# A decoder layer in 16 batches: jobs of each engine written out in an order of their own, constant rows stacked by transfers, the mean as an addend

**Profile.** The page is one execution under the profiler, slowest core; times in us unless marked ns, Lnnn a source line. Parts: engine busy times, 40 slices in busy tenths (PEclk is TensorE's granted clock), DMA queues, the critical chain, the costliest instruction groups (busy, mean ns, idle before and its releaser), DMA issues. The chain is left out here.

```text
span 692.6 us, 15721 instructions
## 1 busy us (share of the span) xinstructions
PE 601.2 (87%) x5195; PEld 475.9 (69%) x5242; DVE 529.2 (76%) x1367; ACT 354.1 (51%) x1078; POOL 411.7 (59%) x466
## 2 busy tenths in 40 slices
PE   1777688989999999999999999999999999967562
PEld 1665466777777777778777777777777777646451
DVE  5957285879797888888897979797979797874632
ACT  1112546456565656474747565656565565544120
POOL 3711344746566757675767575767777776665333
PEclk9769899999999999999999999999999999989686
DMA  7141707070614352343435251607080807010000
GB/s 178 46 137 33 223 2 211 15 200 27 187 41 144 83 159 84 121 121 111 129 107 132 85 154 61 179 30 210 4 235 0 239 0 217 11 43 2 16 15 31
DMA packets 54011, 69.68 MB, mean 101 GB/s; under 512 B 7241, under 2 KB 50640, under 8 KB 50898
## 3 DMA queue, kind: packets, MB, share of 16 engines
q1 hardware_dynamic: 50156, 68.71, 34.0%
q10 hardware_dynamic: 3814, 0.46, 0.5%
HBM read 39.52 MB, written 29.36 MB: 99 GB/s over the span
## 5 line engine op out<-in xcount | busy, mean ns | idle before, releaser
L875 DVE TENSOR_REDUCE negmax<-max_bank 128x2 f32<-128x512 f32 (+1 forms) x192 | 123.7, 683 | 23.9 <-PE max_bank L1543 19.6
L580 POOL TENSOR_SCALAR part<-qk_rest 128x512 bf16<-128x512 f32 x32 | 21.1, 659 | 115.7 <-DVE qk_rest L832 90.4
L1135 ACT ACTIVATE wqkv_in<-prob_bank 128x512 f32<-128x512 f32 x96 | 55.4, 599 | 25.6 <-PE prob_bank L1454 25.4
L643 POOL TENSOR_TENSOR latprob<-latprob,latinv 128x512 f32<-128x512 f32 x16 | 16.7, 1042 | 85.3 <-DVE latinv L897 85.3
L1135 ACT ACTIVATE wg<-prob_bank 128x512 f32<-128x512 f32 x96 | 53.8, 597 | 4.4 <-PE heads_bank L1476 2.7
L1454 PE MATMUL prob_bank<-qs,ks 99*128 99x256 bf16 x256 | 50.1, 279 | 4.0 <-DMA qs<-negmaxT 2.8
L1549 PE MATMUL max_bank<-ks,qs 96*128 96x256 bf16 x256 | 49.6, 275 | 4.5 <-issue 3.2
L1257 ACT ACTIVATE latprob<-dense_bank,latmax 128x64 f32<-128x64 f32 x128 | 38.1, 323 | 28.5 <-DVE latmax L862 28.5
L591 POOL TENSOR_SCALAR wtmp<-wout_in,norm_moments,norm_inv 128x256 f32<-128x256 f32 x32 | 40.9, 1284 | 12.0 <-issue 12.0
L1155 ACT ACTIVATE part<-dense_bank,qkb 128x256 bf16<-128x256 f32 x64 | 26.8, 470 | 40.3 <-PE dense_bank L1358 40.3
L1358 PE MATMUL dense_bank<-xT_hi,wqk_hi 128*128 128x256 f32 x128 | 40.7, 318 | 7.2 <-DVE xT_lo L808 5.6
(11 more groups left out here) (275 smaller groups left out, 2173.0 us busy)
## 6 DMA issues: line engine op xcount, KB each, us to landing
stack_dram<-part SPq DMA_DIRECT2D x32, 384.0 KB, 3.3
qs<-stack_dram SPq DMA_DIRECT2D x16, 768.0 KB, 5.4
ks<-stack_dram SPq DMA_DIRECT2D x16, 768.0 KB, 8.1
stack_dram<-part SPq DMA_DIRECT2D x32, 256.0 KB, 2.5
x_in<-in_x_dram SPq DMA_DIRECT2D x16, 256.0 KB, 8.1
stack_dram<-part SPq DMA_DIRECT2D x32, 128.0 KB, 2.0
x_res<-in_x_dram SPq DMA_DIRECT2D x16, 256.0 KB, 8.1
out_dram<-wtmp SPq DMA_DIRECT2D x16, 256.0 KB, 2.2
```

Source lines behind the costliest of these rows:

```text
L580: pool.tensor_scalar(part[1][:, o], qk_rest[:, o], 0.0, 1.0, ALU.add, ALU.mult).then_inc(parts23, 1)
L875: dve.tensor_reduce(dst, src, AX_X, ALU.max, negate=True).then_inc(max_read, 1)
L1135: act.activation(dst, src, ACT.Exp, scale=LOCAL_SCALE).then_inc(exp_done, 1)
```

**Timings so far.**

| | before |
|---|---|
| time, median of 3 | 695.08 us |
| profiled execution | 694.29 us |
| its span | 692.6 us |
| PE busy | 601.2 us (87%) |
| DVE busy | 529.2 us (76%) |
| POOL busy | 411.7 us (59%) |
| ACT busy | 354.1 us (51%) |
| mean granted clock of TensorE | 0.951 |

**Reference program.**

```python
# layernorm(x) = (x - mean) / sqrt(var + 1e-5) over the features
local  = windowed_softmax(q @ k.T / 4) @ v            # 16 heads of 16, keys before the query only, up to 128 back
remote = softmax(rq @ rk.T / 4, earlier chunks) @ rv @ rout_w + rout_b
gate   = sigmoid(local @ gl_w + remote @ gr_w)        # one for each head
x = layernorm(x + (gate * local + (1 - gate) * remote) @ out_w + out_b)
q, k, v = norm(x) @ Wq + bq, norm(ctx) @ Wk + bk, norm(ctx) @ Wv + bv
x = layernorm(x + softmax(q @ k.T / 16) @ v @ Wo + bo)
x = layernorm(x + clip((x @ sign(w).T) * scale + bias, -100, 100))
```

**Patch.** It has four parts. First, the helper that leaves out batches that don't exist is gone: each engine gets `opening()` and `closing()`, in which the jobs ahead of the loop and behind it are written out one by one, in an order of their own on each engine, and the loop's `turn` has a new order with larger distances between the jobs of one batch (the feed-forward product is at distance 6 where it was 4). The loop runs turns 8 to 15 on TensorE, GpSimd and ScalarE, 7 to 14 on VectorE, 10 to 15 on SyncE. The order of jobs over the three dense banks changes with it. Second, the constant rows of the stacks (3 rows of 16 x 256 elements in each of four) are copied by transfers in place of VectorE. Third, the setup of bias rows, remote weights and output weights is three jobs where it was one. Fourth, GpSimd's normalising adds minus the mean, which ScalarE computes beside the inverse root, in place of subtracting the mean.

```diff
 
-DENSE = (("latents", 1), ("x1T", 3), ("v1", 1), ("crossq", 3), ("latscores", 1), ("u", 3), ("cross", 3),
-         ("remote1", 2), ("latprobT", 1), ("crossT", 3), ("latout", 1), ("xT", 0), ("ffnT", 4), ("q", 0),
-         ("ctxT", 2), ("heads0", 2), ("heads1", 2), ("crossout", 3), ("maxT", 1), ("k", 0), ("ffn", 4),
-         ("mixT", 2), ("v0", 0), ("attn", 2), ("remote0", 1))
+DENSE = (("ffnT", 6), ("attn", 4), ("crossT", 5), ("ffn", 6), ("ctxT", 4), ("crossout", 5), ("x1T", 4),
+         ("latout", 3), ("crossq", 4), ("latents", 1), ("maxT", 2), ("v0", 1), ("remote0", 3), ("u", 4),
+         ("heads0", 3), ("v1", 1), ("heads1", 3), ("xT", 0), ("remote1", 3), ("q", 0), ("k", 0), ("latprobT", 2),
+         ("latscores", 1), ("cross", 4), ("mixT", 3))
...
-def turns(eng, turn, longest):
-
-
-    start = longest + 2
-    stop = start + (B - start) // 2 * 2
-    for i in range(0, start):
-        turn(Turn(i, i % 2))
+def turns(eng, turn, start, stop):
+
+
     with eng.Fori(start, stop - 1, 2) as i:
         turn(Turn(i, start % 2))
         turn(Turn(i + 1, (start + 1) % 2))
-    for i in range(stop, B + longest):
-        turn(Turn(i, i % 2))
...
+            def set_edges(q):
+
+                if q.first:
+                    sp.wait_ge(consts_ready, EDGE_STEPS)
+                    for n in range(2):
+                        for o, stack in enumerate((qs, ks)):
+                            sp.dma_start(stack[n][SR:ROWS, :, :], edge[SR:ROWS, o, :].unsqueeze(1).to_broadcast(
+                                [ROWS - SR, H, S])).then_inc(edges_in, 16)
...
             def turn(T):
-                load_context(T.at(2))
                 load_x(T.at(0))
-                load_residual(T.at(1))
-                move_maxima(T.at(1))
-                store_output(T.at(6))
+                load_context(T.at(3))
+                store_output(T.at(8))
+                load_residual(T.at(2))
+                store_parts(T.at(1), 1, PARTS)
+                load_stacks(T.at(1))
+                move_maxima(T.at(2))
                 store_parts(T.at(0), 0, 1)
-                store_parts(T.at(0), 1, PARTS)
-                load_stacks(T.at(0))
-                move_bias_rows(T.at(0))
-
-            turns(sp, turn, 6)
+
...
-                    pool.tensor_scalar(dst[:, k, 0:width], src[:, k, 0:width], norm.moments[:, k, 0:1],
-                                       norm.inv[:, 0, k:k + 1], ALU.subtract, ALU.mult).then_inc(inc, 1)
-
-            @per_batch
+                    pool.tensor_scalar(dst[:, k, 0:width], src[:, k, 0:width], norm.minus[:, k:k + 1],
+                                       norm.inv[:, 0, k:k + 1], ALU.add, ALU.mult).then_inc(inc, 1)
...
-            def setup_edges():
-                for n in range(2):
-                    for o, stack in enumerate((qs, ks)):
-                        step(dve.tensor_copy(stack[n][SR:ROWS, :, :], edge[SR:ROWS, o, :].unsqueeze(1).to_broadcast(
-                            [ROWS - SR, H, S])), False)
...
-            @per_batch
-            def edges_output(q):
+            def bias_rows(q):
                 if q.first:
-                    setup_edges()
-                    setup_output()
+                    setup_bias_rows()
+
+            def remote_weights(q):
+                if q.first:
+                    setup_remote()
+
+            def output_weights(q):
...
-            def inverse_root(norm, seq):
+            def inverse_root(norm, seq, minus=True):
 
                 act.wait_ge(norm.var_ready, seq + 1)
                 act.activation(norm.log[:, :, :], norm.var[:, :, :], ACT.Ln).then_inc(norm.log_ready, 1)
+                if minus:
+                    act.activation(norm.minus[:, :], norm.moments[:, :, 0], ACT.Copy, scale=-1.0)
                 act.wait_ge(norm.log_ready, seq + 1)
                 act.activation(norm.inv[:, :, :], norm.log[:, :, :], ACT.Exp, scale=-0.5
                                ).then_inc(norm.inv_ready, 1)
```

```diff
+            def opening():
+                x_transposed(batch(0))
+                queries_keys(batch(0), 0)
+                queries_keys(batch(0), 1)
+                latents(batch(0))
+                values(batch(0), 0)
+                turn_weights(batch(0), 0, 2)
+                values(batch(0), 1)
+                x_transposed(batch(1))
+                turn_weights(batch(0), 2, 3)
+                fold_columns(batch(0))
+                queries_keys(batch(1), 0)
+                multiply_queries(batch(0))
+                latent_scores(batch(0))
+                queries_keys(batch(1), 1)
+                multiply_values(batch(0))
+                max_unit(batch(0), 1)
+                max_unit(batch(0), 2)
+                latents(batch(1))
+                max_unit(batch(0), 3)
+                max_unit(batch(0), 4)
+                values(batch(1), 0)
+                max_unit(batch(0), 5)
+                max_unit(batch(0), 6)
+                max_unit(batch(0), 7)
+                max_unit(batch(0), 8)
+                max_unit(batch(0), 9)
+                max_unit(batch(0), 10)
+                values(batch(1), 1)
+                max_unit(batch(0), 11)
+                max_unit(batch(0), 12)
+                x_transposed(batch(2))
+                max_unit(batch(1), 1)
...
             def turn(T):
+                scores(T.at(3), 2, 1)
+                ffn_transposed(T.at(6))
+                max_unit(T.at(2), 9)
+                attention_out(T.at(4))
+                scores(T.at(3), 2, 2)
+                max_unit(T.at(2), 10)
+                cross_transposed(T.at(5))
+                heads(T.at(3), 1, 0, 4)
+                ffn(T.at(6))
+                scores(T.at(3), 3, 0)
+                max_unit(T.at(2), 11)
+                scores(T.at(3), 3, 1)
+                context_transposed(T.at(4))
+                cross_out(T.at(5))
+                max_unit(T.at(2), 12)
+                x1_transposed(T.at(4))
+                scores(T.at(3), 3, 2)
+                latent_out(T.at(3))
+                heads(T.at(3), 2, 0, 4)
+                cross_queries(T.at(4))
+                latents(T.at(1))
+                max_transposed(T.at(2))
+                heads(T.at(3), 3, 0, 4)
+                values(T.at(1), 0)
+                remote(T.at(3), 0)
+                context_values(T.at(4))
+                heads_back(T.at(3), 0)
+                values(T.at(1), 1)
+                heads_back(T.at(3), 1)
+                x_transposed(T.at(0))
+                scores(T.at(2), 0, 0)
+                scores(T.at(2), 0, 1)
+                max_unit(T.at(1), 1)
+                remote(T.at(3), 1)
+                max_unit(T.at(1), 2)
+                scores(T.at(2), 0, 2)
+                queries_keys(T.at(0), 0)
+                max_unit(T.at(1), 3)
+                queries_keys(T.at(0), 1)
+                latent_shares_turned(T.at(2))
+                scores(T.at(2), 1, 0)
                 scores(T.at(2), 1, 1)
+                max_unit(T.at(1), 4)
+                latent_scores(T.at(1))
                 scores(T.at(2), 1, 2)
-                latents(T.at(1))
-                multiply_queries(T.at(1))
+                max_unit(T.at(1), 5)
+                cross_scores(T.at(4))
+                mixed_transposed(T.at(3))
+                max_unit(T.at(1), 6)
                 heads(T.at(2), 0, 0, 4)
+                max_unit(T.at(1), 7)
                 scores(T.at(2), 2, 0)
-                x1_transposed(T.at(3))
-                scores(T.at(2), 2, 1)
-                values(T.at(1), 1)
-                scores(T.at(2), 2, 2)
-                scores(T.at(2), 3, 0)
-                cross_queries(T.at(3))
-                scores(T.at(2), 3, 1)
-                latent_scores(T.at(1))
-                context_values(T.at(3))
-                multiply_values(T.at(1))
-                max_unit(T.at(1), 1)
-                max_unit(T.at(1), 2)
-                cross_scores(T.at(3))
-                remote(T.at(2), 1)
-                max_unit(T.at(1), 3)
-                max_unit(T.at(1), 4)
-                heads(T.at(2), 1, 0, 4)
-                max_unit(T.at(1), 5)
-                latent_shares_turned(T.at(1))
-                max_unit(T.at(1), 6)
-                cross_transposed(T.at(3))
-                scores(T.at(2), 3, 2)
-                latent_out(T.at(1))
-                max_unit(T.at(1), 7)
                 max_unit(T.at(1), 8)
-                x_transposed(T.at(0))
-                heads(T.at(2), 2, 0, 4)
-                max_unit(T.at(1), 9)
-                max_unit(T.at(1), 10)
-                ffn_transposed(T.at(4))
-                queries_keys(T.at(0), 0)
-                max_unit(T.at(1), 11)
-                max_unit(T.at(1), 12)
-                heads(T.at(2), 3, 0, 4)
-                context_transposed(T.at(2))
-                heads_back(T.at(2), 0)
-                heads_back(T.at(2), 1)
-                cross_out(T.at(3))
-                turn_weights(T.at(0), 0, 2)
```

(167 more changed lines are left out.)

1460 lines of the change are left out of this document (1261 added, 199 removed).

**After the run.** Run time went down by 4.2%.

The changed kernel takes 667.43 us (median of 4 runs, 663.96 to 668.95) where the kernel before took 696.48 us beside it (4 runs, 692.86 to 699.94). The ratio is 0.9578, 95% interval 0.9544 to 0.9611: 4.2% faster. 666 us was forecast.

The account below looks back on a forecast made before the run. The prediction took TensorE to bound the full kernel, with gains mostly at the two ends: 4 (loop) + 14 (end) + 7 (start) + 3 (edge copies, setup) + 1 (addend form) = 29 us off 695, so 666 us, range 650 to 683 us.

Parts of the forecast that it names:

- The start: Start: queries and keys of batches 1 and 2 run ahead, 6 us; clock 1 us; edge copies and setup 3 us.
- 3 us for the clock: Both ends: clock granted below full makes matmuls longer; 1 us gained at the start, 2 us at the end.
- The end: End: products of batches 13 and 14 fill 12 of 39 idle us between batch 15's steps, plus 2 us of clock.
- the last normalising passes: Last batch's chain: GpSimd's normalising passes may shorten with the addend form, 1 us gained.
- The loop: Loop: matmuls stay, so only TensorE's idle 1 us per stretch can come back, 4 us over about eight turns.
- the strongest way to the other side: Loop: products wait for VectorE or the stacks, 5 us in each of eight turns, 710 us; slower by over 1%: 0.06.
- GpSimd's addend form: GpSimd's normalising: shorter passes worth nothing in the loop, 1 us in the last batch's chain.
- Edge copies and setup pieces: Start: edge copies leave VectorE for transfers and setup comes in pieces; 3 us of that reach the end.

**Why the prediction came out right, and where its terms did not.**

The forecast was 666 us, the kernel takes 667.4 us, and the reason given was the right one in outline: TensorE bounds the loop, so the gain has to come from the two ends, where it idled and ran at half clock. But two terms of the sum were wrong by more than 10 us, in opposite directions, so that the time came out this close by luck.

The main cause of the gain is the opening written out in an order of its own. With the same loop, and both ends in the order of the loop's turn, the kernel took 688.1 us; with the opening written out and the closing still uniform, 667.8 us. So some 20 of the 29 us are the opening's (27.6 us between the two profiled spans). The smaller parts (edge rows by transfers, setup in pieces, the addend form) bring 6.1 us in the old order; the written-out closing adds at most 3 us, less than runs of one kernel differ; and the loop's new turn, with its larger distances, brings nothing on balance: with both ends uniform the old turn gave 688.2 us and the new one 688.1 us. The written-out opening starts the second batch's transposition at 30 in place of 49 us, and TensorE has done 875 in place of 772 matmuls at 140 us.

Term by term:

- The start was put at 10 us (6 for waits, 1 for the clock, 3 for edge copies and setup). Measured against equal work it is 21.3 us. The waits for the first stacks and for VectorE were counted, but not that the idle time and the half clock go together: TensorE idled for 10.1 us less in this stretch (43.9 to 33.8 us), and for the other 11 us it was busy for less time with equal work. An estimate from the traces puts some 7 of these down to the clock: TensorE was busy at 1.2 GHz for 23.7 us before and for 8.6 us after, and a loop turn with some 3 us at that clock takes 1.2 to 1.6 us more, so full clock gives back about half of the difference. The other 4 us go with the new order itself, in which a turn of the loop keeps TensorE busy for 34.4 us at full clock where it was 35.1 us. 3 us for the clock was the whole forecast, both ends together; this one stretch gave some 7 us. Also missed was the mixing in the later turns of the opening: with only the first three turns' jobs written out, batch 8 came at 273.1 us, between 281.1 us (none) and 262.2 us (all).
- The end was put at 14 us, and 1 us for the last normalising passes. Measured at equal work it is 16.3 us. The mechanism held, later batches' chains filled with products of batches that trail behind, but it needs no written-out closing: with the closing in the loop's order the kernel took 667.8 us, within the spread of the runs with it written out. The loop's new turn alone, with its larger distances, brings 10.3 us there; its order and its distances were not run apart. The smaller parts bring 3.8 us.
- The loop was put at 4 us gained over eight turns. This step failed: a turn takes 37.53 us in place of 36.09 us, 10.0 us lost over seven turns. The prediction took TensorE's full turn as a floor that a new order could only approach, and named the loss as the strongest way to the other side (5 us a turn); it was 1.44 us a turn. The cause is VectorE: operations with both inputs in SBUF, and casts and scalings out of SBUF, now run beside GpSimd's masks, sums and subtractions, and wait for them. One of 0.19 us takes 1.23 us in every turn, and a sum that took 0.69 us takes 1.53 us right ahead of the low part of queries and keys that TensorE waits for, 1.37 us a turn. The clock then makes it dearer: in four of the seven turns it fell to 1.2 GHz for some 3 us at this wait, and these turns take 37.9 to 38.3 us where the other three take 36.7 us. So 6.1 of the 10.0 us are the clock and 3.9 us the longer turn. With two of GpSimd's operations cut to a few columns, which leaves the rest of their outputs out, a turn took 35.03 us and the kernel 646.7 us; VectorE's busy time in the seven turns fell by 19.0 us, the turns by 17.5 us, and the clock stayed full. That is 1.1 us a turn less than the 36.09 us of the old order, and 0.7 us of it is TensorE's shorter busy time at full clock, so TensorE's full turn was no fixed floor either. But the old kernel had all of GpSimd's work to wait for, so what the new order would be worth without the waits stays open, and with it how much of the 17.5 us is GpSimd's results coming sooner.
- GpSimd's addend form was put at 1 us, since GpSimd has slack. It is worth about 6 us: with the mean subtracted again, the changed kernel took 673.5 us (670.7 to 675.6, where the changed kernel's own runs reach from 664.0 to 669.0). The passes take 0.51 to 0.65 us where they took 1.01 to 1.34 us, and each stands in a batch's chain wherever TensorE has nothing else to do: 5.9 us at the start, 3.5 us at the end, while in the turns 3.5 us were lost.
- Edge copies and setup pieces were put at 3 us. They were not run apart from the addend form. With all three, but in the old order, the kernel took 688.2 us, 6.1 us less than before, and the start gave 2.1 us of it, which leaves little room for 3 us in that order. What they are worth under the new opening was not run.

So the sum came out within 2 us because 11 us too little at the start, 1 us too little at the end and 14 us too much in the loop nearly cancel. That is luck: nothing in the prediction ties these errors to each other.

**What to carry to other kernels.**

In this software pipeline over batches the start is where a hand-written order paid, because jobs of the next batches can run between the setup's, and because the later turns of the opening gained from it too; the drain needed only the loop's new turn, not an order of its own. A new order of the loop has to be checked for pairs, not only for sums of busy time: list VectorE's operations that read only SBUF, and see what GpSimd runs at that moment. Look at single turns, too: a mean granted clock of 0.97 over the loop hid four drops to half clock, each of which cost about as much as the wait at which it came. An engine with slack still has latency, and halving an operation of its own is worth its time wherever a batch's chain is the limit.

**What the runs showed of the hardware.**

- A GpSimd tensor_scalar on 128x256 f32 with subtract and multiply takes 1.22 us, with add and multiply 0.56 us (128x192: 1.01 and 0.51 us). The form costs more than the size. Subtracting reads the mean from the tile of moments and adding reads it from a tile of its own; the runs do not separate the two.
- VectorE's waits for GpSimd depend on where it reads. In both traces, reads of PSUM (reductions, subtractions from a bank, scalar_tensor_tensor) beside a GpSimd operation stayed within 0.03 us of their shortest time; a tensor_tensor from SBUF beside GpSimd's 1.28 us sum took 1.04 us more on average (9 cases), beside its 1.2 us subtraction 0.5 us more (18 cases, 0.1 to 0.8 us), and a cast of 32 columns beside the second mask part 0.34 us more (8 of 10 cases).
- Moving 4 x 24 KB of constant rows by transfers took 0.7 to 1.6 us each to issue and none of VectorE's time, which had been 5.5 us.
- In the seven turns of the loop the granted clock was 0.97 in the kernel after, where TensorE idles for 2.3 us a turn, and 1.00 in the kernel before and in the run with GpSimd's operations cut, where it idles for 1.0 and 0.7 us a turn. The 0.97 is four stretches of some 3 us at 1.2 GHz, each beginning within 0.4 us of the end of a wait of 1.37 us; a turn with one is 1.2 to 1.6 us longer.
